# Attention over the context in split fp32r products, with the FFN units, two sign passes and the context sums in another order

**Profiler page.** How to read it: one execution, slowest core, us unless ns; L and a number is a source line. 1 busy time by engine, 2 the same in 40 slices (tenths; PEclk the granted TensorE clock), 3 DMA queues, 4 the chain that set the end, 5 groups by cost and what they waited for, 6 DMA issues and landing times.

```text
span 400.6 us, 6583 instructions; the slowest of 8 cores (397.7 to 400.6 us)
## 1 busy us (share of the span) xinstructions
PE 385.3 (96%) x2367; PEld 296.9 (74%) x2367; DVE 351.8 (88%) x545; ACT 335.1 (84%) x444; POOL 51.6 (13%) x70
## 2 busy tenths in 40 slices
PE   4988999989999999999999999999999999999996
PEld 4846787668777867778777877787777877777665
DVE  3569799879999999999999999999999999997374
ACT  1268999989999889999799879987999899976435
POOL 2023111110210112011111111011201400112000
PEclk9999999999999999999999999999999999999999
DMA  7999999999999999999999699998999899599301
GB/s 185 297 330 342 331 344 341 310 347 337 340 337 346 341 346 332 330 344 321 322 337 349 246 300 329 352 354 262 311 337 355 268 307 347 229 236 331 130 2 46
DMA packets 18324, 119.69 MB, mean 299 GB/s; under 512 B 2838, under 2 KB 3489, under 8 KB 4215
## 3 DMA queue, kind: packets, MB, share of 16 engines
q1 hardware_dynamic: 16994, 118.05, 88.2%
q0 software_dynamic: 864, 1.07, 1.3%
q10 hardware_dynamic: 434, 0.15, 0.2%
HBM read 118.62 MB, written 0.63 MB: 298 GB/s over the span
## 4 chain that ended last, share of the span: by engine, by line
PE 61%; DMA 16%; ACT 8%; DVE 6%; issue 6%; SPq 1%; DVEq 0%; ACTq 0%
PE proj L424 27%; DMA raw<-in_w 16%; PE acc L501 14%; PE t_pre L523 4%; PE y_ps L603 3%; ACT w_hi L919 2%; PE proj L501 2%; PE t_pre L405 1%; DVE w_lo L1294 1%; PE seg_ps L589 1%; PE proj L814 1%; PE acc L878 1%; PE t_mix L578 1%; ACT L982 1%; SPq L303 1%
## 5 line engine op out<-in xcount | busy, mean ns | idle before, releaser
L1294 DVE TENSOR_TENSOR w_lo<-raw,w_hi 128x2048 fp32r<-128x2048 f32 x48 | 108.3, 2289 | 0.7 <-ACT w_hi L921 0.5
L921 ACT CAST w_hi<-raw 128x2048 fp32r<-128x2048 f32 x48 | 91.3, 1912 | 3.4 <-DMA raw<-in_w 3.4
L1284 DVE SCALAR_TENSOR_TENSOR w_lo<-raw,gnw,w_hi 128x1024 fp32r<-128x1024 f32 x64 | 79.1, 1293 | 1.1 <-ACT w_hi L912 1.1
L424 PE MATMUL proj<-w_hi,h_hi 128*112 128x512 f32 x192 | 79.6, 415 | 0.0
L424 PE MATMUL proj<-w_lo,h_hi 128*112 128x512 f32 x192 | 75.7, 394 | 0.0
L424 PE MATMUL proj<-w_hi,h_lo 128*112 128x512 f32 x192 | 75.4, 393 | 0.0
L912 ACT ACTIVATE w_hi<-raw,gnw 128x1024 fp32r<-128x1024 f32 x64 | 70.1, 1149 | 2.0 <-DMA raw<-in_w 2.0
L1379 DVE SCALAR_TENSOR_TENSOR conv<-t_pre,par,conv 128x111 f32<-128x111 f32 (+2 forms) x240 | 59.6, 325 | 6.3 <-ACT conv L959 6.2
L501 PE MATMUL acc<-w_hi,y_hi 128*112 128x512 f32 x112 | 45.7, 408 | 0.9 <-DVE y_lo L1412 0.9
L383 POOL TENSOR_TENSOR skip<-hid,rows 112x512 f32<-112x512 f32 x16 | 21.4, 1340 | 188.4 <-ACT hid L973 188.4
L501 PE MATMUL acc<-w_lo,y_hi 128*112 128x512 f32 x112 | 44.1, 394 | 0.0
(11 more groups left out here) (225 smaller groups left out, 592.1 us busy)
## 6 DMA issues: line engine op xcount, KB each, us to landing
raw<-in_w SPq DMA_DIRECT2D x108, 1024.0 KB, 17.0
raw<-in_ctx_t SPq DMA_DIRECT2D x1, 1504.0 KB, 16.7
raw<-in_ctx_n SPq DMA_DIRECT2D x1, 1500.0 KB
raw<-in_w SPq DMA_DIRECT2D x1, 512.0 KB, 12.2
decay<-in_x SPq DMA_DIRECT2D x2, 224.0 KB, 4.3
hid<-in_ffn_bias POOLq DMA_DIRECT2D x1, 448.0 KB, 10.1
out_x<-base SPq DMA_DIRECT2D x1, 224.0 KB, 2.4
out_x<-base SPq DMA_DIRECT2D x2, 112.0 KB, 1.9
```

The costliest lines, as they stand in the source:

```text
L424: mm = pe.matmul(dst, l[:, k, :], w(u)[:, cols(j)], start=first and j == 0 and n == 0, stop=last and j == len(k_tiles) - 1 and n == 2)
L921: nc.scalar.copy(hi_of(u)[:], raw_slot(u)).then_inc(hi_done, 1)
L1284: a = stt(lo_of(u)[:, c], raw_slot(u)[:, c], gnw[:, t:t + 1], hi_of(u)[:, c].bitcast(F32), ALU.mult, ALU.subtract)
L1294: tt(lo_of(u)[:], raw_slot(u), hi_of(u)[:].bitcast(F32), ALU.subtract).then_inc(lo_done, 1)
```

**Old kernel.**

| what | value |
|---|---|
| median of three runs | 402.87 us (402.78 to 403.26) |
| profiled execution, its own time | 402.4 us |
| its span, slowest core | 400.6 us (other cores 397.7 to 399.7) |
| TensorE busy over the span | 385.3 us (96%) |
| VectorE, ScalarE, GpSimd busy | 351.8, 335.1, 51.6 us |
| granted TensorE clock, mean of the core | 0.999 |

**Computes.**

```python
x = x + _L0_attn_ref(_layernorm(x), ...)            # mixer: in_proj 18560x1024, out_proj 1024x8192
x = x + _L0_xattn_ref(_layernorm(x), ctx_4096)
x = x + _L0_ffn_ref(_layernorm(x), ...)

def _L0_xattn_ref(query, key):
    a = jnp.einsum('bqd,bkd->bqk', query, key)
    e = jax.nn.softmax(a, axis=-1)
    return jnp.einsum('bqk,bkd->bqd', e, key)

def _L0_ffn_ref(x, weight, bias, gate_w, in_channel_scale, out_channel_scale):
    xf = x.reshape(-1, H)
    routing = softmax(xf @ gate_w.T)
    in_scale = routing @ in_channel_scale
    out_scale = routing @ out_channel_scale
    out = xf * in_scale @ sign(weight).T * out_scale + bias
```

**Change tried.**

- The context product is made of three fp32r products in place of one float32 product: ScalarE's pass that sums the context rows now writes into three separate high parts, GpSimd subtracts them from the rows to get the low parts, ScalarE's copy of the turned softmax rounds it, and VectorE subtracts for its low part.
- The FFN units are loaded, signed and used in the order 0, 2, 1, 3, so that the first bank is finished before the two narrower ones are begun, and these one after the other.
- Units 0 and 2 get their signs before the softmax's exp, units 1 and 3 behind the copy of the turned softmax. Before, units 0 and 1 had them behind that copy, and 2 and 3 behind the copies of the scaled input.
- The context sums are turned ahead of the first part of x1, where they followed its second part.
- The factor for the output scale is made before the scaled pieces.

```diff
--- before
+++ after
@@ -53,6 +53,7 @@
 QUARTER = HALF // 2
 PIECES = [(0, 2), (2, 4), (4, 6), (6, 8)]
 ROWS = 32
+FFN_ORDER = [0, 2, 1, 3]
 STORES = [(0, HALF), (HALF, HALF + QUARTER), (HALF + QUARTER, D)]
 SPARE_HI = 2
 WARM_START, WARM_H = 6, 3
@@ -92,7 +93,7 @@
     split_units = [u for u in range(N_MIX) if u not in whole]
     fine = [u for u in split_units if u < FINE_END and u not in is_out]
     place = {u: n for n, u in enumerate(split_units)}
-    place.update({N_MIX + n: len(split_units) + n for n in range(N_FFN)})
+    place.update({N_MIX + f: len(split_units) + n for n, f in enumerate(FFN_ORDER)})
     with ExitStack() as ctx:
         def sb(name, shape, dt=F32):
             return ctx.enter_context(nc.sbuf_tensor(name, shape, dt))
@@ -164,6 +165,7 @@
         hi_half, lo_half = sem("hi_half"), sem("lo_half")
         ln_step, ln_added, eps_added, pow_set, h_turned, h_hi_done, h_lo_done = (
             sem(n) for n in ("ln_step", "ln_added", "eps_added", "pow_set", "h_turned", "h_hi_done", "h_lo_done"))
+        ctx_low, pt_low = sem("ctx_low"), sem("pt_low")
         h_copied, pow_done, pad_set, route_cleared = sem("h_copied"), sem("pow_done"), sem("pad_set"), sem("route_cleared")
         ctx_summed, sums_turned, x1_turned, x1_copied = (sem(n) for n in ("ctx_summed", "sums_turned", "x1_turned", "x1_copied"))
         ones_set, gate_sum_mm, gate_sum_done, mean_diag, mean_mm, centred_done = (
@@ -278,11 +280,14 @@
 
         stream_t, centred = conv[:, 0:KD, :], h_all[:]
         ctx_sum, minus_mean_1, ctx_sum_rows = sb("ctx_sum", [P, CK])[0:LC, :], small[:, 49:50], acc[1][0:S, 0:LK]
-        unread = w_hi[place[N_MIX] % RING_HI][0:LC, 0:D]
+        def ctx_part(ring, c):
+
+            return ring[(len(split_units) + c // 2) % len(ring)][0:LC, c % 2 * D:(c % 2 + 1) * D]
+
+        prob_hi, prob_lo = y_hi[0:LC, 0:CK, :], y_lo[0:LC, 0:CK, :]
         gate_sum, minus_mean, logits = small[:, 40:40 + NE], small[:, 48:49], small[:, 32:32 + NE]
         diag_mean, mean_row = y[:, 0:S], acc[0][:, P:P + S]
         prob = gate[:, 0:LK]
-        prob_t = gate_rows[0:LC, HALF:HALF + CK * S].rearrange("p (c i) -> p c i", c=CK)
         tall_route, bias, out_scale = gate_rows[:, HALF + CK * S:HALF + (CK + 1) * S], hid, skip
         wide_exp = y[:, 2 * P:3 * P]
 
@@ -310,9 +315,9 @@
                 sp.dma_start(tall_scales[0][ROWS * n:ROWS * n + NE, lo * P:hi * P], scales_d[:, lo * P:hi * P]).then_inc(scales_in, 16)
             for h in range(2):
                 sp.dma_start(half(tall_scales[1], h)[ROWS * h:ROWS * h + NE, :], half(scales_d[:, D:], h)).then_inc(scales_in, 16)
-            for f in range(N_FFN):
-                sp.wait_ge(lo_done, splits(N_MIX - RAW + 4 + f))
-                sp.dma_start(ffn_slot(f), w_d[N_MIX + f]).then_inc(w_in[(c0 + 4 + f) % RAW], 16)
+            for n, f in enumerate(FFN_ORDER):
+                sp.wait_ge(lo_done, splits(N_MIX - RAW + 4 + n))
+                sp.dma_start(ffn_slot(n), w_d[N_MIX + f]).then_inc(w_in[(c0 + 4 + n) % RAW], 16)
             for n, (lo, hi) in enumerate(STORES):
                 sp.wait_ge(f_done, n + 1)
                 sp.dma_start(out[:, lo:hi], base[:, lo:hi]).then_inc(stored, 16)
@@ -391,6 +396,11 @@
 
             pool.wait_ge(y_added, 2 * G)
             pool.dma_start(bias[:], bias_d).then_inc(bias_in, 16)
+            for c in range(CK):
+                pool.wait_ge(ctx_summed, c + 1)
+                pool.wait_ge(unit_done, N_MIX - RING_LO + 1 + c // 2)
+                nc.gpsimd.tensor_tensor(ctx_part(w_lo, c), ctx_rows[:, c, :], ctx_part(w_hi, c).bitcast(F32), ALU.subtract)\
+                    .then_inc(ctx_low, 1)
             for n, col, count in ((2, 2, 4), (3, 4, 10)):
                 pool.wait_ge(tail_ln, count)
                 nc.gpsimd.tensor_scalar(small[:, 5:6], small[:, 1:2], EPS, None, ALU.add).then_inc(eps_added, 1)
@@ -477,6 +487,14 @@
                 pe.wait_ge(x1_done, 3 + n)
                 lo, hi = LAST_PARTS[n]
                 turn(x1_banks[n], lambda t: base[:, lo + t * P:lo + (t + 1) * P], (hi - lo) // P, S, S).then_inc(x1_turned, 1)
+
+            def turn_sums():
+
+                pe.wait_ge(ctx_summed, CK)
+                pe.wait_ge(x1_done, 2)
+                for c in range(CK):
+                    mm = pe.transpose(ctx_sum_rows[:, c * LC:(c + 1) * LC], ctx_sum[:, c:c + 1].broadcast_to([LC, S]), ident[0:LC, 0:LC])
+                mm.then_inc(sums_turned, 1)
 
             def project_out(u):
 
@@ -504,6 +522,7 @@
                     if last and n == 1:
                         mm.then_inc(x1_out, 1)
                     if last and n == 1 and part == 1:
+                        turn_sums()
                         turn_x1(0)
                 if not last:
                     mm.then_inc(unit_done, 1)
@@ -801,11 +820,6 @@
                 pe.matmul(mean_row, ones[0:S, :], diag_mean, start=True, stop=True).then_inc(mean_mm, 1)
 
             turn_x1(1)
-            pe.wait_ge(ctx_summed, CK)
-            pe.wait_ge(x1_done, 2)
-            for c in range(CK):
-                mm = pe.transpose(ctx_sum_rows[:, c * LC:(c + 1) * LC], ctx_sum[:, c:c + 1].broadcast_to([LC, S]), ident[0:LC, 0:LC])
-            mm.then_inc(sums_turned, 1)
             pe.wait_ge(ctx_in, 16)
             for k in range(KD):
                 for n, (lo, hi) in enumerate(LAST_PARTS):
@@ -822,12 +836,16 @@
                 mm = pe.transpose(proj[1][0:LC, c * S:(c + 1) * S], prob[:, c * LC:(c + 1) * LC], ident[0:S, 0:S])
             mm.then_inc(pt_mm, 1)
             pe.wait_ge(pt_copied, 1)
-            pe.wait_ge(ctx_rows_in, 16)
+            pe.wait_ge(ctx_low, CK)
+
             def attend(q):
 
-                for c in range(CK):
-                    mm = pe.matmul(at_banks[q][0:S, 0:QUARTER], prob_t[:, c, :],
-                                   quarter(ctx_rows[:, c, :], q), start=(c == 0), stop=(c == CK - 1))
+                for n, (p, ring) in enumerate([(prob_hi, w_hi), (prob_hi, w_lo), (prob_lo, w_hi)]):
+                    if q == 0 and p is prob_lo:
+                        pe.wait_ge(pt_low, 1)
+                    for c in range(CK):
+                        mm = pe.matmul(at_banks[q][0:S, 0:QUARTER], p[:, c, :], quarter(ctx_part(ring, c), q),
+                                       start=(n == 0 and c == 0), stop=(n == 2 and c == CK - 1))
                 mm.then_inc(at_mm, 1)
 
             def route_logits(copies, lo, hi):
@@ -881,24 +899,30 @@
                 if last:
                     mm.then_inc(f_mm, 1)
 
-            for f in range(N_FFN):
+            def ffn_unit(f, n):
+
+                lo, hi = STORES[n]
                 pe.wait_ge(hi_done, place[N_MIX + f] + 1)
-                if f == 1:
+                ffn_products(f, f_banks[n], slice(lo % HALF, lo % HALF + hi - lo), f >= 2)
+
+            ffn_unit(0, 0)
+            ffn_unit(2, 0)
+            for n in range(1, len(STORES)):
+                if f_banks[n] is t_mix:
                     pe.wait_ge(xs_done, len(PIECES))
-                for b, (lo, hi) in enumerate(STORES):
-                    if lo // HALF == f % 2:
-                        ffn_products(f, f_banks[b], slice(lo % HALF, lo % HALF + hi - lo), f >= 2)
+                ffn_unit(1, n)
+                ffn_unit(3, n)
 
         @block.scalar
         def _(act):
             def split_hi(u):
 
                 if u >= N_MIX:
-                    act.wait_ge(w_in[(c0 + 4 + u - N_MIX) % RAW], in_count(u))
+                    act.wait_ge(w_in[(c0 + 4 + FFN_ORDER.index(u - N_MIX)) % RAW], in_count(u))
                 else:
                     act.wait_ge(w_in[u % RAW], 16 * (u // RAW + 1))
                 if u >= N_MIX:
-                    after = u + SPARE_HI - RING_HI
+                    after = N_MIX + FFN_ORDER.index(u - N_MIX) + SPARE_HI - RING_HI
                     if after == N_MIX - 1:
                         act.wait_ge(x1_out, len(LAST_PARTS))
                     else:
@@ -913,7 +937,7 @@
                                                  ACT.Copy, scale=gnw[:, t:t + 1])
                     a.then_inc(hi_done, 1)
                 elif u >= N_MIX:
-                    nc.scalar.activation(ffn_sign(u), ffn_slot(u - N_MIX), ACT.Sign).then_inc(hi_done, 1)
+                    nc.scalar.activation(ffn_sign(u), ffn_slot(FFN_ORDER.index(u - N_MIX)), ACT.Sign).then_inc(hi_done, 1)
                 elif u in fine:
                     for n, signal in enumerate((hi_half, hi_done)):
                         nc.scalar.copy(hi_of(u)[:, n * D:(n + 1) * D], raw_slot(u)[:, n * D:(n + 1) * D]).then_inc(signal, 1)
@@ -922,7 +946,7 @@
 
             def in_count(u):
 
-                s = (c0 + 4 + u - N_MIX) % RAW
+                s = (c0 + 4 + FFN_ORDER.index(u - N_MIX)) % RAW
                 return 16 * (len(range(s, N_MIX, RAW)) + 1)
 
             def slot(g, i):
@@ -1038,10 +1062,10 @@
             def sum_ctx(c):
 
                 act.wait_ge(ctx_rows_in, 16)
```

(19 more changed lines are left out.)

**Predicted.** The prediction took TensorE's chain of waits as the bound; about 0.3 us (turning), 0.8 to 1.0 us (context product) and 0.3 us (last bank) make 1.4 to 1.6 us less, giving 401.4 us, range 400.6 to 402.6 us.

**After the run.** Change in run time: -0.36%.

The changed kernel takes 401.5 us in the median of eleven executions against 402.84 us for the kernel before. The ratio is 0.9964, 95% interval 0.9952 to 0.9976, which is 1.45 us less, between 1.0 and 1.9; it is taken from the ten executions of 400.9 to 403.47 us. The profiled execution took 400.93 us (402.4 before), its slowest core 399.1 us (400.6 before).

What follows compares the result with a forecast made beforehand.

Steps and rivals of the forecast that it cites:

- The forecast of 0.8 to 1.0 us: Context product on TensorE: nine fp32r matmuls a quarter take 1.08 us against 1.29, saving 0.8 to 1.0 us over four.
- The second step: Ahead of x1 on TensorE: turning the context sums fills the wait for VectorE's sum, so about 0.3 us go.
- The third step: End of the FFN: with the first bank finished some 2 us earlier, VectorE follows TensorE's end at once, saving 0.3 us.
- The fourth step: GpSimd's three subtraction passes from 366.1 us end at 372.4 to 374.2; the layer norm's power behind them just fits.
- The feared mutual hold-up: VectorE and GpSimd hold each other up, the power comes 3 us late and delays the exp; the time is 404.2 us.
- The step that missed: ScalarE ahead of the exp: the second FFN unit lands at 372.7 us, so its sign ends about 375, before the exp.

**Why the prediction was right, and where a step missed.**

The forecast was 401.4 us, from a tail shorter by 1.4 to 1.6 us. The kernel took 401.5 us, and its tail, from VectorE's first sum of x1 to VectorE's end, is 1.46 us shorter (31.46 to 30.00 us). The interval of the total (1.0 to 1.9 us) is too wide to confirm single terms; the distances within the tail do that.

The main cause of the gain is the context product's pace on TensorE, which is the path there. Three float32 products of 256 columns took 1.29 us a quarter, nine fp32r products 1.07 us; the stage fell from 5.86 to 4.94 us. Put alone on the kernel before, the split made VectorE's work end 0.94 us earlier, and taken out of the changed kernel it made it end 0.91 us later. The forecast of 0.8 to 1.0 us, from a pace of 0.12 us for a matmul in the FFN, held. The Trainium skill ("FP8 and Floating Point Precision", TensorE Precision Notes) says that a true float32 product is four passes through the array. The trace is near that, if an fp32r product counts as one pass: a float32 product took 1.29 / 3 = 0.43 us and an fp32r one 1.07 / 9 = 0.12 us, a factor of 3.6.

The second step, that the turning of the context sums was 0.32 us of serial work and would hide in TensorE's wait for the first sum of x1, held: the three turnings fill TensorE's wait for that sum, the exp came 0.28 us earlier, and with the turning put back alone the end came 0.26 us later.

The third step, that VectorE was the last to finish because all three banks came to it within 2 us, and that the new FFN order lets it follow TensorE at once (0.3 us), held: the distance between the two ends fell from 1.20 to 0.92 us, and with the old order put back alone the end came 0.28 us later. It has a condition that the forecast didn't name: with the signs at their old places the same order ended 0.62 us later than the changed kernel, since TensorE waited for the sign of unit 3. The earlier place of the output factor was not undone by itself; the three terms measured singly (0.94, 0.26 and 0.28 us) make 1.48 us and leave nothing for it.

The fourth step was the risk on GpSimd. Its three passes were put at 6.3 to 8.1 us, with the layer norm's power (the factor from its variance that GpSimd makes in two small instructions) just in time for the exp. These are the rows of the changed kernel's core 0, from its timeline:

```profile
362.59 1.43 POOL L341 TENSOR_SCALAR small<-small 112x1 f32<-112x1 f32 x1 [9.93 <-ACT gate L1022]
...
362.66 1.28 DVE L1308 SCALAR_TENSOR_TENSOR w_lo<-raw,gnw,w_hi 128x1024 fp32r<-128x1024 f32 x1
...
365.44 7.03 POOL L402 TENSOR_TENSOR w_lo<-raw,w_hi 125x1024 fp32r<-125x1024 f32 x3
...
366.14 1.63 DVE L1378 SCALAR_TENSOR_TENSOR base<-proj,small,base 112x512 f32<-112x512 f32 x2 [1.60 <-PE proj L519]
...
372.76 0.57 POOL L408 TENSOR_TENSOR small<-small 112x1 f32<-112x1 f32 x1
...
374.49 0.21 DVE L1625 TENSOR_SCALAR small<-small 112x1 f32<-112x1 f32 x1
```

They took 7.03 us, and the power was ready at 373.33, 1.16 us before VectorE's instruction at 374.49. The feared mutual hold-up didn't come: VectorE's two sums of x1, in the middle of the subtractions, took 1.63 us (1.64 before), and without any subtraction on GpSimd the exp stood where it was (8.59 us behind the first sum, 8.60 with it). The Trainium skill ("SBUF — State Buffer", Who interferes with whom) says that a VectorE instruction with two inputs in SBUF contends with a GpSimd instruction that reads SBUF, and one with at most one SBUF input, outside the two-port modes, does not. The trace agrees on both sides: GpSimd's tiny operation took 1.43 us beside VectorE's weight split of `raw` and `w_hi` and 0.22 us at 372.46, while the sums read one operand from a bank and lost nothing.

The step that missed, on some cores, is "the second FFN unit lands at 372.7 us, so its sign ends about 375, ahead of the exp". It took one landing for all, that of core 0, 5.88 us behind VectorE's first sum, which was the latest of the eight cores in the trace of the kernel before; on the others it was 0.8 to 5.1 us. The exp is on time as long as the unit lands within about 6.7 us (the exp stands at 8.6, a sign takes 1.9), so there were 0.8 us of room beside a spread of 5 us. In the changed kernel's profiled execution the landings lay from 0.6 to 7.7 us. ScalarE stood 0.6, 0.96 and 1.60 us for this load on three of eight cores, and on two the exp came 0.2 and 0.9 us late; the later of them ended its work 0.9 us later than the cores without delay. Before, the exp waited for no load. In the six other runs one core of 48 had a landing past 6.7 us. The total in the profiled execution didn't show it, because that core came out of the mixer 1.0 us ahead of the slowest. Whether it shows in the median was not settled: in the run with only one sign ahead of the exp no unit landed later than 6.45 us, so it was no test of it.

**What to carry to other kernels.**

Where TensorE is the path and an operand can be rounded and subtracted on engines that idle, three fp32r products beat one float32 product, here by 0.22 us in each 1.29; with the product that needs the late low part put last, the extra subtraction was ready 0.24 us before it was read. Finish the widest output bank first when another engine must empty them all: the tail then is one bank's work, if what feeds the new order (here the signs) is also moved. Work that waits for a transfer shouldn't stand ahead of a critical instruction in an engine's program when it can stand behind it: with the second sign behind the exp the kernel's tail was as short (30.02 us against 30.00). The landing time of one core, or of eight cores in one execution, is no bound: take the room that is left and hold it against the spread over the cores.

**What the runs showed of the hardware.**

A matmul of 256 columns takes about 0.12 us in fp32r, whichever of the three products, and in float32 0.43 us a product, on TensorE at the upper clock (granted 1.00, 2.4 GHz). The second FFN unit, 1 MB, was issued 7.5 us ahead of VectorE's first sum on all cores of both kernels, and took 8.3 to 13.4 us from issue to landing over the eight cores of the kernel before and 8.1 to 15.2 us over those of the changed kernel: a spread of 5 and 7 us, beside terms of 0.3 us. Three subtractions of 125 x 1024 on GpSimd took 2.40, 2.36 and 2.36 us; the first ran beside VectorE's first two sums of x1, the third did not. The distances within the tail repeat to 0.06 us over the cores of a run wherever the granted clock is 1.00 and no load is late, so terms of 0.3 us could be told apart from single profiles although the total times of these runs were 415 to 421 us.
